# Graph attention, second edge stage: where one over the sum of exponents is applied

## The edit

The one-hots stay plain: ScalarE finishes them with a single relu over all eight columns, ahead of the exponential. One over the sum goes into the exponents `ex` instead, by one more VectorE multiplication of 128x64, and `weighted` waits for it (`m_r`). TensorE waits once a group for the one-hots, and VectorE waits for them no more before it writes `ssum`.

```diff
--- before.py
+++ after.py
@@ -1506,17 +1506,16 @@
         smax = sb("h_smax", [P, COLS])
         ex = sb("h_ex", [P, COLS, HEADS])
         ssum = sb("h_ssum", [P, COLS])
-        minus = sb("h_minus", [P, COLS])
         pK = ctx.enter_context(nc.psum_tensor("h_pK", [P, GROUP, CH, D], F32))
         pA = ctx.enter_context(nc.psum_tensor("h_pA", [P, GROUP, 512], F32))
         m_idx = s.sem("h_idx")
         m_g = [[s.sem(f"h_g{r}_{n}") for n in range(PAIRS)] for r in range(DEEP)]
         m_row = [s.sem(f"h_row{u}") for u in (0, 1)]
         m_kt = [s.sem(f"h_kt{u}") for u in (0, 1)]
-        m_v, m_rowdist, m_coldist, m_oht, m_dcol, m_oh, m_k, m_pr, m_d, m_ex, m_V, m_agg, m_acc, m_r, m_minus = (
+        m_v, m_rowdist, m_coldist, m_oht, m_dcol, m_oh, m_k, m_pr, m_d, m_ex, m_V, m_agg, m_acc, m_r = (
             s.sem("h_" + n) for n in ("v", "rowdist", "coldist", "oht", "dcol", "oh", "k", "pr", "d", "ex", "V", "agg", "acc",
-                                      "r", "minus"))
-        LINKS = 3
+                                      "r"))
+        LINKS = 4
 
         def number(i, u):
             return WIDE * i + u
@@ -1593,7 +1592,8 @@
                 def collect(i, u):
                     b = number(i, u)
                     for n in range(GROUP):
-                        pe.wait_ge(m_oh, b * GROUP + n + 1)
+                        if n == 0:
+                            pe.wait_ge(m_oh, b + 1)
                         if n % 2 == 0:
                             pe.wait_ge(m_V, b * PAIRS + n // 2 + 1)
                         if before(i, u, WIDE):
@@ -1642,16 +1642,9 @@
                     last.then_inc(m_coldist, 1)
 
                 def select_columns(i, u):
-                    b = number(i, u)
-                    act.wait_ge(m_coldist, b + 1)
-                    act.wait_ge(m_r, b + 1)
-                    act.activation(minus[:, :], ssum[:, :], ACT.Copy, scale=-1.0).then_inc(m_minus, 1)
-                    act.wait_ge(m_minus, b + 1)
-                    for n in range(COLS):
-                        last = act.activation(OH[:, u % 2, n, :], OH[:, u % 2, n, :], ACT.Relu, bias=ssum[:, n:n + 1],
-                                              scale=minus[:, n:n + 1])
-                        if n % CH == CH - 1:
-                            last.then_inc(m_oh, 1)
+                    act.wait_ge(m_coldist, number(i, u) + 1)
+                    act.activation(OH[:, u % 2, :, :], OH[:, u % 2, :, :], ACT.Relu, bias=s.ones[:, 0:1], scale=-1.0
+                                   ).then_inc(m_oh, 1)
 
                 def step(i, u, left=None):
                     b = number(i, u)
@@ -1662,9 +1655,9 @@
                     column_distances(i, u)
                     if ahead:
                         select_rows(*after(i, u, WIDE, 2))
+                    select_columns(i, u)
                     act.wait_ge(m_d, b + 1)
                     act.activation(ex[:, :, :], sc[:, :, :], ACT.Exp, scale=float(HD) ** -0.5).then_inc(m_ex, 1)
-                    select_columns(i, u)
 
                 for u in (0, 1):
                     row_distances(0, u)
@@ -1687,6 +1680,7 @@
 
                 def weighted(i, u):
 
+                    v.wait_ge(m_r, number(i, u) + 1)
                     for n in range(PAIRS):
                         rv = R[:, u % DEEP, 2 * n:2 * n + 2, :, D:].rearrange("p n c (h d) -> p (n c) h d", d=HD)
                         v.tensor_tensor(rv, rv, ex[:, n * 2 * CH:(n + 1) * 2 * CH, :].unsqueeze(3)
@@ -1729,13 +1723,13 @@
                                     ALU.subtract).then_inc(m_d, 1)
                     fill(2)
                     v.wait_ge(m_ex, b + 1)
-                    if past:
-
-                        v.wait_ge(m_oh, b * GROUP)
                     v.tensor_reduce(ssum[:, :], ex[:, :, :], X, ALU.add).then_inc(m_v, 1)
                     fill(3)
                     v.wait_ge(m_v, b * LINKS + 3)
-                    v.reciprocal(ssum[:, :], ssum[:, :]).then_inc(m_r, 1)
+                    v.reciprocal(ssum[:, :], ssum[:, :]).then_inc(m_v, 1)
+                    v.wait_ge(m_v, b * LINKS + 4)
+                    v.tensor_tensor(ex[:, :, :], ex[:, :, :], ssum[:, :].unsqueeze(2).to_broadcast([P, COLS, HEADS]),
+                                    ALU.mult).then_inc(m_r, 1)
 
                 sweep(v, GROUPS, WIDE, step)
                 end = (GROUPS // WIDE, GROUPS % WIDE - 1)
```

## The computation

```python
q = (x @ Wq.T + bq).reshape(N, 8, 32)      # k and v alike
score = jnp.einsum('ehd,ehd->eh', q[src], k[dst]) / np.sqrt(32)
attn = jax.nn.softmax(score, axis=1)       # over the 8 heads of one edge
m = v[src] * attn[:, :, None]
h = jax.ops.segment_sum(m, dst, num_segments=N).reshape(N, 256)
```

## The kernel as it stood

| What | Value |
|---|---|
| median of three runs | 7510.91 us (7509.1 to 7526.3) |
| the profiled execution | 7516.53 us, span 7514.7 us |
| PE matmul busy, share of the span | 5719.9 us, 76% |
| VectorE (DVE) busy | 5121.3 us, 68% |
| ScalarE (ACT) busy | 3488.4 us, 46% |
| GpSimd (POOL) busy | 4257.2 us, 57% |

### Its profile

The page is one execution under the profiler, slowest core; times in us unless marked ns, Lnnn a source line. Parts: engine busy times, 40 slices in busy tenths (PEclk is TensorE's granted clock), DMA queues, the critical chain, the costliest instruction groups (busy, mean ns, idle before and its releaser), DMA issues. The chain is left out here.

```text
span 7514.7 us, 138494 instructions
## 1 busy us (share of the span) xinstructions
PE 5719.9 (76%) x27346; PEld 4750.0 (63%) x27347; DVE 5121.3 (68%) x16132; ACT 3488.4 (46%) x9940; POOL 4257.2 (57%) x4830
## 2 busy tenths in 40 slices
PE   4478887888887884199979777777777777776399
PEld 3367676666666763199965566666666666654298
DVE  8766666666666667633346688888888888878622
ACT  1133333333333331033321477777777777764133
POOL 2377777777777774100001577777777777754122
PEclk9777777777777776599989989988898999887599
DMA  2344444444444444411115788888888888865111
GB/s 90 101 120 119 120 120 119 119 119 120 120 118 120 119 119 133 144 55 54 54 60 187 242 271 268 265 264 268 270 267 269 274 269 269 264 211 187 62 55 47
DMA packets 628641, 1211.86 MB, mean 161 GB/s; under 512 B 107668, under 2 KB 334856, under 8 KB 628582
## 3 DMA queue, kind: packets, MB, share of 16 engines
q0 software_dynamic: 244608, 752.35, 33.9%
q1 hardware_dynamic: 285236, 330.36, 13.9%
q10 hardware_dynamic: 98738, 128.50, 4.9%
HBM read 1074.36 MB, written 136.43 MB: 161 GB/s over the span
## 5 line engine op out<-in xcount | busy, mean ns | idle before, releaser
L1552 POOL DMA_INDIRECT h_R<-qv_d,h_idx x1856 | 1892.4, 1020 | 555.4 <-issue 464.9
L588 POOL DMA_INDIRECT e_R<-hq_d,e_idx x1856 | 1802.5, 971 | 712.6 <-issue 523.9
L1603 PE MATMUL h_pA<-h_R,h_OH 128*128 128x256 f32 x3712 | 1063.1, 450 | 504.4 <-ACT h_OH L1651 397.4
L654 PE MATMUL e_pA<-e_R,e_W 128*128 128x256 f32 x3712 | 1344.1, 540 | 0.0
L1603 PEld LDWEIGHTS h_pA<-h_R,h_OH 128*128 128x128 f32 x3712 | 829.8, 229 | 739.0 <-ACT h_OH L1651 406.6
L654 PEld LDWEIGHTS e_pA<-e_R,e_W 128*128 128x128 f32 x3712 | 1026.7, 283 | 228.2
L1588 PE MATMUL h_pK<-h_kt,h_OHT 128*128 128x256 f32 x3712 | 873.6, 387 | 115.0 <-DVE h_prod L1679 102.6
L1588 PEld LDWEIGHTS h_pK<-h_kt,h_OHT 128*128 128x128 f32 x3712 | 710.6, 193 | 236.5 <-DVE h_prod L1679 127.1
L1679 DVE TENSOR_TENSOR h_prod<-h_pK,h_R 128x1024 f32<-128x1024 f32 x464 | 559.7, 1218 | 375.0 <-DMA h_R<-qv_d,h_idx 352.3
L692 ACT ACTIVATE e_ab<-e_dab 128x8 f32<-128x8 f32 x232 | 48.4, 209 | 1570.0 <-DVE e_dab L804 1570.0
L1651 ACT ACTIVATE h_OH<-h_OH,h_ssum,h_minus 128x128 f32<-128x128 f32 x1856 | 739.5, 480 | 7.8
(11 more groups left out here) (314 smaller groups left out, 9109.7 us busy)
## 6 DMA issues: line engine op xcount, KB each, us to landing
h_kt<-k_d SPq DMA_DIRECT2D x928, 128.0 KB
e_drow<-drow_d SPq DMA_DIRECT2D x232, 256.0 KB
h_drow<-drow_d SPq DMA_DIRECT2D x232, 256.0 KB, 5.2
e_R<-hq_d,e_idx POOLq DMA_INDIRECT x1856
h_R<-qv_d,h_idx POOLq DMA_INDIRECT x1856, 4.7
x_d<-f_x ACTq DMA_DIRECT2D x98, 256.0 KB, 2.3
gxrow<-x_d SPq DMA_DIRECT2D x98, 256.0 KB, 2.6
qv_d<-p_qvk ACTq DMA_DIRECT2D x98, 256.0 KB, 2.1
```

Of the source, the lines that this page charges most:

```text
L588: g.indirect_dma_start(R[:, u, n // CH, n % CH, 0:D + 1], None, s.hq_d[:, :], bass.IndirectOffsetOnAxis(ap=idx[:, u, n:n + 1], axis=0)).th ...
L654: last = pe.matmul(pA[:, u % 2, half, n % 2, :], W[:, u % 2, n * CH + j, :], R[:, u, n, j, 0:D], start=j == 0, stop=j == CH - 1)
L1552: g.indirect_dma_start(R[:, r, n // CH, n % CH, :], None, s.qv_d[:, :], bass.IndirectOffsetOnAxis(ap=idx[:, k, r, n:n + 1], axis=0)).then_ ...
L1603: last = pe.matmul(pA[:, n, 0:D], OH[:, u % 2, n * CH + j, :], R[:, u % DEEP, n, j, D:], start=j == 0, stop=j == CH - 1)
```

## A guess before measuring

The prediction took GpSimd's gathers, 1856 x 1.32 = 2,450 us, to bound the second edge stage. Nothing per group and 0 to -1 us at the end gave 7,510 us, range 7,495 to 7,528.

## Timing with the edit

The edit hardly moved the run time (+0.19%).

The changed kernel took 7533.45 us (median of 20 runs, 7522.06 to 7544.92). The kernel before took 7521.35 us over 20 runs (7503.32 to 7526.48), its first three among them, some 10 us more than the median of those three. The ratio is 1.0019, 95% interval 1.0012 to 1.0025: some 14 us slower by the ratio, 12.1 us by the medians, against a forecast of no change.

The account below looks back on a forecast made before the run.

Parts of the forecast that it names:

- GpSimd sets the pace, and never waits for the engines that the change touches: Second edge stage: GpSimd's eight gathers for each of 232 groups set the pace; no wait for matmuls exceeds 0.3 us.
- what ScalarE saves buys nothing in the stage: Second edge stage: eight ScalarE passes of 480 ns a group, 739.5 us busy in all, go, saving nothing per group.
- the drain after the last gather: End of the second edge stage, after the last group: the only part that can shrink, by about a microsecond.
- the longer VectorE chain fits into VectorE's slack: VectorE, each group: the added pass and its wait, some 0.3 us, fit inside 1.5 us of waiting for gathered data.
- that the matmuls behind the weighting finish at about the same time or earlier: TensorE, each group: matmuls that waited 397.4 us for ScalarE's one-hots end no later, though the weighting is delayed.
- that the gathers alone fill 1,856 x 1.32 us: GpSimd, second edge stage: the same 1,856 gathers take 2,450 us before and after, and the other engines follow them.
- a way to faster: GpSimd's longer gathers could shrink when ScalarE is quieter; no size given, chance of faster by over 0.3% 0.08.
- The way to slower that was named: Added VectorE pass holds GpSimd up fully, 232 x 0.218 = 51 us, giving 7,562 us; chance of over 0.3% slower 0.06.

Follow-up runs that it names:

- run 211: No run label: of 220 gathers before the change that started during a weighting pass with at least 140 ns left, 211 were long.

## Looking back

### Why the prediction was wrong, and what of it was right

The prediction gave 7,510 us with a range of 7,495 to 7,528 and 86% for a change within 0.3%. The ratio of 1.0019 is within 0.3%, but it is a real loss of some 14 us, and 7533.45 us lies outside the range. Some 10 us of the distance are not the change's: over its 20 runs the kernel before took 7521.35 us, where the forecast started from the 7510.91 of the first three. On 7510.91 the same ratio gives 7,525 us, inside the range, so that the time fell outside is in part chance; that the loss was put at nothing is not.

**Right: GpSimd sets the pace, and never waits for the engines that the change touches.** Its idle time ahead of the gathers was 555.4 us before and after, and no wait for the sums was longer than 0.3 us.

**Right: what ScalarE saves buys nothing in the stage.** Eight passes of 480 ns became one of 1,133 ns, and only the drain after the last gather shrank, by 0.9 us between the two traces, where the forecast had about a microsecond.

**Right, and not enough: the longer VectorE chain fits into VectorE's slack.** It grew from 5.75 to 6.12 us between the start of a group's second product and the start of its weighting (VectorE's two passes that multiply the gathered v by the exponentials), 0.37 us where the forecast had 0.3, and VectorE still waited for gathered data.

**Wrong, without harm: that the matmuls behind the weighting finish at about the same time or earlier.** The last of a group's collecting matmuls ended 11.4 us (median) after the start of the group's second product, where it had been 11.0: they waited no more for the one-hots, and longer for the weighting. No gather waited over 0.3 us for them, so this cost nothing.

**Wrong, and the cause of the miss: that the gathers alone fill 1,856 x 1.32 us, whatever VectorE does, and the change costs nothing per group.** This step took the mean gather of 1,020 ns as a property of the gather; the forecast knew that some gathers last longer than most, but thought at best of ScalarE as the cause, and only as a way to faster. A gather that nothing disturbs took 946 to 949 ns; the rest is time in which GpSimd is held up by VectorE's weighting, which multiplies one tile in SBUF by another. (Time held up is here all gather time above 949 ns and the time of GpSimd's copies of indices above 210 ns.) An engine that waits on no semaphore was still slowed by VectorE, and the profile books that as its busy time. The main cause of the loss is that the longer chain moved the weighting to a dearer place between two gathers: the most frequent start went from 500 to 600 ns behind a gather's start to 900 to 1,000, the time held up from 162.9 to 174.8 us, and the stage from 2493.7 to 2505.6 us, 11.9 us each, in one trace of each kernel. Single executions of one kernel spread over 23 us, so these two traces show where the time of an execution goes; that the two kernels differ in it on the mean, and by the place of the weighting, rests on the runs below. The remaining 2 of the 14 us are within this spread.

Three runs or pairs of runs show it; a fourth says nothing on it:

- With a reduction of the same length in place of the new multiplication the kernel was as slow as the changed one (ratio to the kernel before 1.0020, 1.0011 to 1.0029); with the multiplication simply left out it was level with the one before (1.0003, 0.9994 to 1.0012). The medians of the two lie 8.7 us apart. So it is the length of the chain. The single trace of the kernel without the multiplication has 181.7 us held up, more than the changed kernel's 174.8, which speaks against this; but give each start of the weighting the time held up that such a start had in the trace before the change, and the estimate for it is 157 to 162 us, level with the 162 before, and 174 to 186 us for the changed kernel.
- With the exponents in PSUM the weighting reads only one tile from SBUF: the mean gather was 947 ns, and the kernel before took 7343.19 us (ratio 0.9774), the changed one 7340.51 us (0.9771). The loss is gone with the hold-up, although 386 and 403 gathers there started during a weighting pass with at least 140 ns to run; none of them lasted over 1,000 ns.
- With two unused reductions added to the chain of the changed kernel, VectorE did more and the kernel took 7422.60 us against 7504.67 us before the change (0.9898, 0.9880 to 0.9915): the weighting then most often started 100 to 200 ns behind a gather's start (81 of 232 groups), and the time held up fell to 81.2 us. Had the cost grown with the chain, it would have been some 0.5% slower.
- With one unused reduction the kernel took 7590.02 us (1.0110), but from another cause: VectorE stood idle for 285 us without a wait that the profile shows. The trace has 217 packets of instruction loads where the changed kernel has 38, and they fall into these stretches; that VectorE waited for them is likely and not shown by a run.

**The way to slower that was named, that the new pass holds GpSimd up for its whole length in every group (51 us), was the right kind of effect on the wrong instruction.** The gathers that met the pass of 227 ns (32, counted 130 ns after their start) lasted 0.4 us too long in the whole trace; it was the old pass of 1.2 us, twice a group, that did it.

The Trainium skill, page "SBUF — State Buffer", section "Who interferes with whom", has the rule: "A DVE instruction with two SBUF inputs contends with a GpSimd instruction that reads SBUF". The trace agrees, if an indirect gather counts as such an instruction: of the 220 gathers before the change that started during a weighting pass (both operands in SBUF) with at least 140 ns to run 211 were long, and of those that met a product (one operand in PSUM) none of 408. On this the same section of the Trainium skill infers the contrary, that descriptor generation needs only the write side, so that a `tensor_tensor` would not stall it; the measurement decides, and here it did hold the gathers up.

### What to carry to other kernels

Compare the mean of an instruction with its median before you call an engine's rate fixed: here 1,020 against 949 ns, with the held-up copies of indices, was 6.5% of the stage (162.9 of 2493.7 us), hidden in the busy time of the engine that set the pace. Where such an engine works to a steady beat, a change on another engine can cost or save by its place within the beat alone, with either sign, and a longer or shorter chain must be judged by where it puts the pass that interferes. The lasting remedy is to take the interference away, here by keeping one operand in PSUM (2.3%), not to tune the delay.

### What the runs showed of the hardware that was not expected

An indirect gather of 128 rows is held up by a VectorE pass of 1.2 us over two SBUF tiles if it starts during that pass with at least some 140 ns of it to run (211 of 220 such gathers before the change, 215 of 231 after); it then ends some 820 ns after the pass. Where this was the first of the two passes, the next gather starts 0.3 us later, when the second pass has some 10 ns left, and is not held up. A PSUM operand in that pass takes the hold-up away (none of 386 such gathers over 1,000 ns, mean of all 947 ns). Adding 0.5 us of useless VectorE work to each group of the changed kernel made it 1.2% faster (0.9898 against 1.0019). Adding half of that brought out 285 us of VectorE idle time that no wait explains; the trace then has 179 more packets of instruction loads, and nearly all of the longer idle stretches (72 of 76) lie beside one.
